# Own tile scanned from an empty state beside the K products and joined per token; products interleaved singly; five table loads

## The edit

The own tile is scanned from an empty state (maximum NEG_INF, q and p zero) while the K products run. For each token two clamped exponentials, of the own sum (own_w) and of the prefix state (prefix_w), then join it with the merged state. GpSimd normalises all blocks of tiles 2 to 7, ScalarE none of them; GpSimd adds V's mix of tile 7 and makes the products b2v and bv. The global net moves behind the seventh K tile, and the first turn of the gate's state behind the reciprocal. The products of V that stand between the layers of the nets are issued one chunk or one matmul step at a time. Table loads go from nine to five. The diff is cut; semaphore names, buffers' places and removed functions are left out.

```diff
 EDGES = 4
-POOL_V = (2, 4, 6)
+POOL_V = (2, 4, 6, 7)
...
         def ln_scalar(n):
-            return LN_SCALAR.get(n, (3,))
+            return LN_SCALAR.get(n, ())
...
                 G.tensor_tensor(rstd[:, n, 0:nb], var_eps[:, n, 0:nb], power[:, 0:nb], ALU.pow).then_inc(s_rstd, 1)
                 pool.wait_ge(s_nm, n + 1)
                 pool.wait_ge(s_rstd, n + 1)
-                a, b = ln_scalar(n)[0], ln_scalar(n)[-1] + 1
-                G.tensor_tensor(shift[:, n, a:b], neg_mean[:, n, a:b], rstd[:, n, a:b], ALU.mult).then_inc(s_shift, 1)
+                if ln_scalar(n):
+                    a, b = ln_scalar(n)[0], ln_scalar(n)[-1] + 1
+                    G.tensor_tensor(shift[:, n, a:b], neg_mean[:, n, a:b], rstd[:, n, a:b], ALU.mult
+                                    ).then_inc(s_shift, 1)
...
             add_v(6)
+            pool.wait_ge(s_kv, 2 * M)
+            pool.wait_ge(s_ex, 2)
+            pool.wait_ge(s_q, M)
+            G.tensor_tensor(b2v, b2v, kv[:, 1, :, :], ALU.mult).then_inc(s_b2v, 1)
+            pool.wait_ge(s_ex, 4)
+            pool.wait_ge(s_b2v, 1)
+            G.tensor_tensor(bv, ex[TOKEN_Y], kv[:, 1, :, :], ALU.mult).then_inc(s_bv, 1)
+            add_v(7)
             pool.wait_ge(s_rscale, M)
             G.tensor_tensor(d_own, d_own, xt_own[:, :, 0:TN], ALU.add).then_inc(s_radd, 1)
+            pool.wait_ge(s_wro, 32)
+            G.tensor_scalar(w_o[:, :, :], w_o[:, :, :], 0.5, None, ALU.mult).then_inc(s_wo, 1)
...
+            def own_exponentials(kind, sign):
+                act.wait_ge(s_arg, M * (kind + 1))
+                S.activation(ex[kind], ex[kind], ACT.Exp, scale=sign).then_inc(s_ex, 1)
...
             tanh_logit(0)
-            normalise(3)
...
             exponentials(1)
-            normalise(4)
             store_shares(4)
             exponentials(2)
-            normalise(5)
             store_shares(5)
             exponentials(3)
-            normalise(6)
+            own_exponentials(STATE_W, 1.0)
             store_shares(6)
+            own_exponentials(TOKEN_W, -1.0)
             exponentials(4)
-            normalise(7)
+            own_exponentials(STATE_Y, 1.0)
             store_shares(7)
+            own_exponentials(TOKEN_Y, -1.0)
             exponentials(5)
+            act.wait_ge(s_mix0, 2 * M)
+            for m in range(M):
+                S.activation(d_own[:, m, :], d_own[:, m, :], ACT.Copy, scale=scalar(R_MIX, m)).then_inc(s_rscale, 1)
+            exponentials(6)
+            exponentials(7)
+            act.wait_ge(s_merge, 4)
+            S.activation(cand_exp[:, :, :], cand_rel[:, :, :], ACT.Exp).then_inc(s_mexp, 1)
+            for join, sign, weight_of in ((1, -1.0, own_w), (2, 1.0, prefix_w)):
+                act.wait_ge(s_earg, M * join)
+                S.activation(weight_of, weight_of, ACT.Exp, scale=sign).then_inc(s_eexp, 1)
+            act.wait_ge(s_den, 1 + M)
+            S.activation(rec, den, ACT.Ln).then_inc(s_ln, 1)
+            act.wait_ge(s_ln, 1)
+            S.activation(rec, rec, ACT.Exp, scale=-1.0).then_inc(s_rec, 1)
             S.preload_act_table(ACT.Gelu)
             global_act(0)
             global_act(1)
             act.wait_ge(s_const, 2)
             global_act(2)
-            S.preload_act_table_set(EXP_LN_SET)
-            exponentials(6)
-            act.wait_ge(s_mix0, 2 * M)
-            for m in range(M):
-                S.activation(d_own[:, m, :], d_own[:, m, :], ACT.Copy, scale=scalar(R_MIX, m)).then_inc(s_rscale, 1)
-            exponentials(7)
-            act.wait_ge(s_merge, 4)
-            S.activation(cand_exp[:, :, :], cand_rel[:, :, :], ACT.Exp).then_inc(s_mexp, 1)
-            act.wait_ge(s_const, 6)
-            act.wait_ge(s_rel, 1)
-            for kind, sign, start in ((STATE_Y, -1.0, vecs[:, FIRST:FIRST + M]), (TOKEN_Y, 1.0, neg_first)):
-                for m in range(M):
-                    S.activation(ex[kind][:, m, :], rel[:, m, :], ACT.Relu, scale=sign, bias=start[:, m:m + 1]
-                                 ).then_inc(s_relu, 1)
-                if kind == STATE_Y:
-                    for exp_kind, scale in ((STATE_W, 1.0), (TOKEN_W, -1.0)):
-                        act.wait_ge(s_arg, M * (exp_kind + 1))
-                        S.activation(ex[exp_kind], ex[exp_kind], ACT.Exp, scale=scale).then_inc(s_ex, 1)
-            act.wait_ge(s_relu, 2 * M)
-            for kind in (STATE_Y, TOKEN_Y):
-                S.activation(ex[kind], ex[kind], ACT.Exp, scale=-1.0).then_inc(s_ex, 1)
-            S.preload_act_table(ACT.Gelu)
-            gelu1(1)
-            gelu2(1)
-            gelu3(1)
-            tanh_logit(1)
+            act.wait_ge(s_vadd, len(POOL_V))
             for m in range(M):
                 act.wait_ge(s_rown, m + 1)
                 S.activation(r_tanh[:, m, :], ps[:, R_PAIR + m, :], ACT.Tanh, scale=0.5).then_inc(s_rt, 1)
-            S.preload_act_table_set(EXP_LN_SET)
-            act.wait_ge(s_den, 1)
-            S.activation(rec[:, :, :], den[:, :, :], ACT.Ln).then_inc(s_ln, 1)
-            act.wait_ge(s_ln, 1)
-            S.activation(rec[:, :, :], rec[:, :, :], ACT.Exp, scale=-1.0).then_inc(s_rec, 1)
-            S.preload_act_table(ACT.Gelu)
-            gelu1(2)
-            gelu2(2)
-            gelu3(2)
-            tanh_logit(2)
+            for c in range(1, CYCLES):
+                gelu1(c)
+                gelu2(c)
+                gelu3(c)
+                tanh_logit(c)
             S.preload_act_table(ACT.Silu)
             for m in range(M):
                 act.wait_ge(s_st, M * (CYCLES - 1) + m + 1)
...
+            def scan_starts():
+                V.memset(own_o[:, :, 0:1], NEG_INF).then_inc(s_start, 1)
+                V.memset(own_q[:, :, 0:1], 0.0).then_inc(s_start, 1)
+            def scan_o(m):
+                dve.wait_ge(s_kv, m + 1)
+                dve.wait_ge(s_negdecay, 1)
+                dve.wait_ge(s_start, 2)
+                V.tensor_tensor_scan(own_o[:, m, 1:1 + TN], decay[:, m:m + 1].to_broadcast([P, TN]),
+                                     kv[:, 0, m, :], own_o[:, m, 0:1], ALU.add, ALU.max).then_inc(s_o, 1)
+            def relative():
                 dve.wait_ge(s_o, M)
-                V.tensor_tensor(rel, scans[O][:, :, 0:TN], kv[:, 0, :, :], ALU.subtract).then_inc(s_rel, 1)
+                V.tensor_tensor(rel, own_o[:, :, 0:TN], kv[:, 0, :, :], ALU.subtract).then_inc(s_rel, 1)
+            def state_arguments():
                 dve.wait_ge(s_rel, 1)
                 for kind, op in ((STATE_W, ALU.min), (TOKEN_W, ALU.max)):
                     for m in range(M):
                         V.tensor_scalar(ex[kind][:, m, :], rel[:, m, :], decay[:, m:m + 1], 0.0, ALU.add,
                                         op).then_inc(s_arg, 1)
-            def scan_q():
+            def output_arguments():
+                dve.wait_ge(s_const, 5)
+                dve.wait_ge(s_arg, 2 * M)
+                for kind, op in ((STATE_Y, ALU.min), (TOKEN_Y, ALU.max)):
+                    if kind == TOKEN_Y:
+                        dve.wait_ge(s_arg, 3 * M)
+                    for m in range(M):
+                        V.tensor_scalar(ex[kind][:, m, :], rel[:, m, :], neg_first[:, m:m + 1], 0.0, ALU.add,
+                                        op).then_inc(s_arg, 1)
+            def own_reach():
+                dve.wait_ge(s_rel, 1)
+                for m in range(M):
+                    V.scalar_tensor_tensor(out=reach[:, m, :], in0=kv[:, 0, m, :], scalar=scalar(FIRST, m),
+                                           in1=reach[:, m, :], op0=ALU.add, op1=ALU.max).then_inc(s_top, 1)
+                dve.wait_ge(s_ramp, 16)
+                for m in range(M):
+                    dve.wait_ge(s_top, m + 1)
+                    V.scalar_tensor_tensor(out=reach[:, m, :], in0=ramp[:, :], scalar=decay[:, m:m + 1],
+                                           in1=reach[:, m, :], op0=ALU.mult, op1=ALU.subtract).then_inc(s_reach, 1)
...
+            def join_arguments():
+                dve.wait_ge(s_reach, M)
+                dve.wait_ge(s_init, 1)
+                dve.wait_ge(s_vadd, 1)
+                dve.wait_ge(s_vmix, M * vector_v_until(1))
+                for target, op in ((own_w, ALU.max), (prefix_w, ALU.min)):
+                    for m in range(M):
+                        V.tensor_scalar(target[:, m, :], reach[:, m, :], o_prefix[:, m:m + 1], 0.0, ALU.add,
+                                        op).then_inc(s_earg, 1)
+            def denominator():
+                dve.wait_ge(s_oden, 2)
+                dve.wait_ge(s_eexp, 1)
+                dve.wait_ge(s_xt, M * NT)
+                V.tensor_tensor(den, own_den, own_w, ALU.mult).then_inc(s_den, 1)
+                dve.wait_ge(s_den, 1)
+                dve.wait_ge(s_eexp, 2)
                 dve.wait_ge(s_init, 2)
                 for m in range(M):
```

(198 more changed lines are left out.)

71 lines of the change are left out of this document (23 added, 48 removed).

## The program it belongs to

```python
def wkv(time_decay, time_first, k, v):
    w, u = -jnp.exp(time_decay), time_first
    def step(carry, kv):
        p, q, o = carry; kt, vt = kv
        no = jnp.maximum(o, u + kt)
        A, Bc = jnp.exp(o - no), jnp.exp(u + kt - no)
        y = (A * p + Bc * vt) / (A * q + Bc)
        no2 = jnp.maximum(w + o, kt)
        A2, B2 = jnp.exp(w + o - no2), jnp.exp(kt - no2)
        return (A2 * p + B2 * vt, A2 * q + B2, no2), y
...
xn = layernorm(x)                       # x: (1, 4096, 256)
s = (sigmoid(xr @ Wr.T) * wkv(decay, first, xk @ Wk.T, xv @ Wv.T)) @ Wo.T
gf = global_net(mean over tokens of xn)            # two GELU layers and a sigmoid
out = xn
for _ in range(3):
    tf = coupling_net(out)              # 256-256-128-64-1, three GELU layers and a sigmoid
    out = out + (0.1 + adaptive_range * (0.7 * gf + 0.3 * tf - 0.5) * 2.0) * twist(out)
result = x + s * silu(out)
```

## The kernel as it stood

| what | value |
|---|---|
| time, median of 3 runs (lowest to highest) | 129.02 us (128.82 to 129.11) |
| time of the profiled execution | 129.78 us |
| its span, slowest core (all cores) | 127.9 us (122.9 to 127.9) |
| mean granted clock by core | 0.956 to 0.988 |
| PE, DVE, ACT, POOL busy | 85%, 72%, 59%, 32% |
| chain that ended last | PE 54%, ACT 23%, DVE 8%, DMA 6%, issue 5% |

### Profiler output for the unedited kernel

The page is one execution under the profiler, slowest core; times in us unless marked ns, Lnnn a source line. Parts: engine busy times, 40 slices in busy tenths (PEclk is TensorE's granted clock), DMA queues, the critical chain, the costliest instruction groups (busy, mean ns, idle before and its releaser), DMA issues.

```text
span 127.9 us, 1275 instructions; the slowest of 8 cores (122.9 to 127.9 us)
## 1 busy us (share of the span) xinstructions
PE 109.0 (85%) x340; PEld 54.7 (43%) x340; DVE 91.7 (72%) x209; ACT 75.4 (59%) x137; POOL 40.4 (32%) x75
## 2 busy tenths in 40 slices
PE   2992999999999959987879999995999995999900
PEld 2991545354455434525354444442334441434200
DVE  0536499686369698563957199999999999527991
ACT  0409868889677979797959042995220299216030
POOL 5276778919970899051000600000000000000030
PEclk9999779999999999999975799999999999999998
DMA  2889989700000000000000000000000040000004
GB/s 63 198 227 347 284 244 281 224 3 5 5 0 0 0 0 0 0 0 0 0 0 0 0 0 5 0 0 0 3 0 0 0 164 0 0 0 0 0 0 164
DMA packets 7404, 7.09 MB, mean 55 GB/s; under 512 B 787, under 2 KB 6883, under 8 KB 7398
## 3 DMA queue, kind: packets, MB, share of 16 engines
q1 hardware_dynamic: 7216, 6.98, 18.5%
q10 hardware_dynamic: 182, 0.05, 0.2%
HBM read 6.50 MB, written 0.52 MB: 55 GB/s over the span
## 4 chain that ended last, share of the span: by engine, by line
PE 54%; ACT 23%; DVE 8%; DMA 6%; issue 5%; POOL 1%; DVEq 0%; ACTq 0%; POOLq 0%
PE ps L1001 18%; PE ps L1028 16%; DMA rows<-rows_in 6%; PE ps L987 5%; PE ps L1076 5%; PE ps L1067 4%; PE ps L1025 2%; ACT weight L518 2%; ACT mixed L619 2%; ACT h L498 2%; ACT x_all L489 2%; DVE prev_v L787 2%; ACT weight L490 2%; PE ps L1090 1%; ACT xn_stage L624 1%
## 5 line engine op out<-in xcount | busy, mean ns | idle before, releaser
L1001 PE MATMUL ps<-x_all,w_kvr 128*128 128x512 f32 x64 | 29.3, 599 | 0.0
L1028 PE MATMUL ps<-mixed,w_kvr 128*128 128x512 f32 x56 | 29.1, 645 | 0.0
L1001 PEld LDWEIGHTS ps<-x_all,w_kvr 128*128 128x128 f32 x64 | 11.8, 190 | 14.8 <-issue 14.8
L462 POOL TENSOR_TENSOR h<-h,x_all 128x512 f32<-128x512 f32 x1 | 1.3, 1264 | 50.9 <-DVE h L962 50.9
L702 DVE SCALAR_TENSOR_TENSOR mixed<-ps,vecs,weight 128x512 f32<-128x512 f32 x14 | 10.5, 748 | 8.5 <-ACT weight L490 8.5
L1028 PEld LDWEIGHTS ps<-mixed,w_kvr 128*128 128x128 f32 x56 | 11.8, 211 | 10.7 <-issue 8.6
L666 DVE BATCH_NORM_STATS2 stats<-x_all 128x6 f32<-128x256 f32 x32 | 11.3, 413 | 4.8 <-DMA x_all<-x 4.8
L486 ACT ACTIVATE prev_v<-ps,one_minus 128x512 f32<-128x512 f32 x14 | 9.7, 690 | 5.9 <-PE ps L987 5.8
L987 PE MATMUL ps<-ident,xn_stage 128*128 128x128 f32 x64 | 8.5, 276 | 5.4 <-ACT xn_stage L478 5.1
L416 POOL TENSOR_SCALAR xn_stage<-x_all,neg_mean,rstd 128x256 f32<-128x256 f32 x20 | 12.9, 652 | 0.7 <-PE ps L987 0.7
L712 DVE TENSOR_REDUCE neg_o<-ps 128x2 f32<-128x1024 f32 x7 | 8.5, 1215 | 6.3 <-PE ps L1028 6.3
(11 more groups left out here) (141 smaller groups left out, 167.0 us busy)
## 6 DMA issues: line engine op xcount, KB each, us to landing
x_all<-x SPq DMA_DIRECT2D x7, 512.0 KB, 10.0
x_all<-x SPq DMA_DIRECT2D x2, 256.0 KB, 4.1
x_all<-x_own_t SPq DMA_DIRECT2D x1, 512.0 KB, 3.5
out<-h SPq DMA_DIRECT2D x2, 256.0 KB, 2.3
w_c<-cn_w SPq DMA_DIRECT2D x1, 256.0 KB, 8.1
w_kvr<-wk_t SPq DMA_DIRECT2D x1, 256.0 KB, 8.2
w_kvr<-wv_t SPq DMA_DIRECT2D x1, 256.0 KB, 9.0
w_kvr<-wr_t SPq DMA_DIRECT2D x1, 256.0 KB, 4.5
```

The source lines that it names most:

```text
L1001: last = mm(ps[:, pair + m, :], w_kvr[:, w, k, m * P:(m + 1) * P], src[:, k, :], start=(k == 0), stop=(k == M - 1))
L1028: last = mm(ps[:, k_pair(n) + m, :], w_kvr[:, 0, k, columns], mixed[:, ring(n, 0), k, :], start=False, stop=(k == M - 1))
```

## Expected

VectorE was taken to bound the kernel, in the V products and, once its gaps fill, the K products. With about even products before the end, 129.0 less 2.1 saved there gave 126.9 us, range 122.8 to 130.6.

## Timing with the edit

Run time went up by 8.9%.

The changed kernel takes 140.92 us (median of 4 runs, lowest 140.05); the kernel before, in the same session, 129.06 us (lowest 128.82). The ratio is 1.0895, 95% interval 1.0805 to 1.0985: it is slower by 9%. Some executions of every kernel here, the kernel before among them (about 137.6 us), were disturbed by a lower clock on a pair of cores or more; the ratio leaves them out, and so does the second of the three times in the table of the experiments.

The account below looks back on a forecast made before the run.

Parts of the forecast that it names:

- the seventh maximum of K near 70 us: End of the K products: VectorE stays full until the seventh maximum, near 70 us.
- about 17 us: VectorE after the seventh maximum: joining, scans and weighted sums before the global factor, about 17 us.
- The seventh K tile to end near 68 us: K products on TensorE: the seventh tile was to end near 68 us, against 73.1 before.
- The two gains that I named: TensorE, seventh K tile: no 2.5 us wait for the global net; no half clock, 2 to 2.6 us over both chunks.
- fill entirely: VectorE during K products: 13.5 to 15 us of added work fills gaps of about 12; some maxima come late.
- the four passes for the reach: VectorE during K products: four added passes, estimated at about 0.7 us each.
- Waits 3 to 8 us: TensorE after V tiles 1 to 3: waits 3 to 8 us, first for the GELUs, then for the first turned state.
- A turned state at 91 us: V stage: first turned state near 91 us, then 25 us of products and a 1.4 wait, ending near 118.5.
- about even: Products before the kernel's end: last V product near 118.5 us against 117.6 before, taken as about even.
- 2.1 us saved: Kernel's end: the third turn no longer follows the last weighted V, so 10.2 us becomes 8.1, saving 2.1.
- the 8.1 of the forecast: Kernel's end: weighted sum, projection, gate, addition and store alone, 8.1 us.
- The rival that I gave: K stage: late maxima hold each tile, the long wait brings two to three half-clock products; 131.0 us; slower given 0.25.

## Afterwards

### Why the prediction was wrong

The forecast was 126.9 us, in a range to 130.6; measured were 140.9. What failed:

- **The term that was missing: GpSimd's passes are paid by VectorE.** The forecast put the seventh maximum of K near 70 us and, "about 17 us" of VectorE's work later, the factor with which the gate's state is first turned. They came at 79.0 us and 20.1 us after it. It had no term for the work moved to GpSimd: the products b2v and bv, V's mix of tile 7 and the halving of the output weights counted as taken off VectorE, for nothing. Between 72 and 85 us these four and the addition to d_own, which comes behind them at 81 us and not at 70 as before, held VectorE for 6.5 us, at the very point on which the reciprocal, the GELU table and the global net now wait. This is the main cause: with those passes cut to one column the kernel took 134.2 us instead of 140.9 and the stage of the V products 45.8 us instead of 52.9; the seventh maximum then came at 75.5 us and the factor 15.9 us after it, so that VectorE's own work had been priced nearly right. Four unrelated GpSimd additions put into the kernel before raised it from 129.1 to 135.6 us. Most passes that suffer read both operands from SBUF, the on-chip memory that both engines read; a maximum over PSUM, TensorE's output memory, kept its 1.21 us beside a running addition. The Trainium skill states it on its page "SBUF — State Buffer", section "Who interferes with whom" (DVE is VectorE): "A DVE instruction with two SBUF inputs contends with a GpSimd instruction that reads SBUF", and it calls the lock on the shared ports exclusive. The trace agrees: two passes over seven columns, 0.36 us by themselves, took 3.02, until GpSimd was done at 83.3 us.
- **"The seventh K tile to end near 68 us" was 7.9 us too early**, by the start of the first V tile at 75.95. 3.1 of them lie in the start, which I left out: the diff moves the row's Exp, a table load and two casts behind the first normalisation on ScalarE, GpSimd's subtraction of the row's parts starts at 14.50 us instead of 12.14, and the next tile's normalisation behind it. With that order put back alone every mark came 2.8 to 3.2 us earlier (139.2 us). The other 4.8 are in the stage of the K products, which took as long as before (41.7 us for 41.8). The two gains that I named were there, the net's wait of 2.5 us and the full clock in the seventh tile. But TensorE now waited 6.3 us in this stage for mixes and exponentials that stood behind the new VectorE passes, against 2.8 before, and one product behind such a wait ran at the lower clock (2.97 us for 1.88). My remark that the gaps "fill entirely" was right and I should have priced it. The missing term is in here too: the four passes for the reach, which prepare the join, took 4.7 us, not 2.8, and four passes of arguments 2.8, not 1.67, both beside additions that GpSimd made there already before the change.
- **"Waits 3 to 8 us"** was right in size: 6.85 us for the GELU, then none for the turned state. But the range stood in a sum that began at 68 us, and it had no term for the clock after the wait: the first R product took 3.8 us for 2.0. How hard it is to escape shows in the kernel with GpSimd's work put back on VectorE, 139.1 us: the wait for the GELU fell to 2.5 us, but on its slowest core one of 3.7 for the turned state and 2.9 us of lower clock took its place.
- **The sum itself does not close.** A turned state at 91 us, 25 us of products and a wait of 1.4 end at 117.4 us and not at 118.5, and 118.5, 0.9 later than before, then counts as "about even". Both slips are small beside the 14 us missed. The stretch itself was priced well: from the layer on the first turned state to the last V product it took 27.1 us.
- **"2.1 us saved" at the end** came out as 0.4. The third turn no longer follows the last weighted V; it precedes the last three. TensorE ends its last product at 128.84 us, but VectorE is at the turn until 128.26 and has three weighted sums to do, so the last of them starts 1.55 us after that product and the output projection 1.78 us. From that last sum to the end it is 8.4 us, close to the 8.1 of the forecast; the wait for it was left out.
- The rival that I gave, late maxima and a second half-clock stretch for 131.0 us, had the right kind of event and, at 2 us above before where 11.9 were measured, a sixth of its size.

Not all is settled. The three edits together (the start, the net and first turn, short GpSimd passes) leave the kernel at 132.8 us, 3.7 above before by the medians and 2.3 by the lowest runs, with the stage of the K products 4.5 us longer than before. One stall of 3.5 us there stands behind two reach passes of 3.3 us beside another GpSimd addition; that this addition stretched them is read from the trace, it was not run without it. And the worth of the join and of the single steps among the layers was not measured by itself: with all three edits the stage of the V products is 42.3 us, 2.4 below before, and the fewer table loads, the scans carried forward and the short steps may each have a part in that.

### What to carry to other kernels

In this kernel work moved from VectorE to GpSimd was free for VectorE only where VectorE read PSUM or stood idle meanwhile. Beside passes with two SBUF operands a GpSimd pass of 2.2 us cost VectorE up to its whole length, however short VectorE's own pass was, so look at both timelines side by side before moving work, and also before carrying VectorE's work to where GpSimd is already busy. When idle gaps of an engine are filled, the waits of whoever stood behind those gaps grow, so price the queue and not the sum of the gaps. A change at one end of a kernel often moves a few small steps at its start; read the first 20 us of the diff as closely as the rest.

### What the runs showed of the hardware

- The shortest VectorE pass can last as long as a running GpSimd pass: one over a single column took 2.17 us in place of 0.16 with the net and the first turn put back, and two over seven columns took 3.02 us in the changed kernel and 2.02 in the loaded kernel before, against 0.36.
- Passes with a single large SBUF operand can be held too: the factor of 128x512 took 2.37 us beside GpSimd's additions against 0.55, and four passes of arguments 2.81 against 1.67. The mixes, which read PSUM and SBUF, kept their 0.74 us beside GpSimd's normalisation.
- It goes both ways: GpSimd's passes of 128x1024 with two operands are at 2.17 to 2.19 us where VectorE leaves them alone, and at 3.17 and 3.21 us between 74 and 81 us, where the two engines hold each other up.
- The same wait of TensorE can leave the clock up or bring it down. With GpSimd's work back on VectorE all eight cores waited 2.54 to 2.56 us for the GELU; on two of them the R product behind took 1.98 us, on the other six 3.5 to 3.8. In the kernel before a wait of 2.38 us left the next layer at 1.98 us on two cores, and one of 2.39 brought it to 3.53 on a third. Behind the longer waits it was at the lower level: 3.54 us (0.55 granted from 62 to 64 us, with the three edits together), 3.73 (a layer of 6.58 us for 3.67), 6.85 and 7.53.
